# Expert groups rounded up to 128 slots in a routed feed-forward kernel: 68 tiles for 71, the last four split between two experts

**Profiler page.** One profiled execution on the slowest core, in us unless ns is written; L12 is line 12 of the kernel. 1 busy time (PEld: TensorE's weight loads), 2 busy tenths in 40 slices (PEclk: granted clock), 3 DMA queues, 4 the chain that ended last, 5 costly groups with the idle time before them and its releaser, 6 DMA issues.

```text
span 532.5 us, 11777 instructions
## 1 busy us (share of the span) xinstructions
PE 440.7 (83%) x3964; PEld 333.8 (63%) x3964; DVE 330.6 (62%) x798; ACT 226.6 (43%) x496; POOL 298.6 (56%) x315
## 2 busy tenths in 40 slices
PE   2889989205469999999999998989889898989945
PEld 2757749104457777777777776666666676656645
DVE  2712477989946667766666776666656566656413
ACT  1675305592024444444444444444443444434303
POOL 5100014000177777777777777777777777777720
PEclk9999979556869999999999999999999999999988
DMA  8900102107155445455444544344444444457349
GB/s 174 225 21 2 48 10 118 67 0 335 44 192 166 156 167 177 172 173 171 171 159 161 162 167 171 128 173 147 151 161 143 161 140 172 139 161 199 113 165 322
DMA packets 48812, 78.38 MB, mean 147 GB/s; under 512 B 21200, under 2 KB 30928, under 8 KB 48400
## 3 DMA queue, kind: packets, MB, share of 16 engines
q1 hardware_dynamic: 36576, 61.19, 32.6%
q0 software_dynamic: 9344, 14.69, 11.0%
q10 hardware_dynamic: 2864, 2.14, 1.3%
HBM read 22.81 MB, written 13.30 MB: 68 GB/s over the span
## 4 chain that ended last, share of the span: by engine, by line
PE 42%; POOL 26%; issue 9%; DVE 8%; DMA 7%; ACT 5%; ACTq 1%; POOLq 0%; DVEq 0%
PE ps L1152 16%; POOL y_rows_of_picks L452 12%; POOL loop_mem L446 12%; PE ps L1165 10%; ACT arena L566 4%; DMA loop_mem<-token_rows,gather_idx 3%; PE ps L1131 3%; PE ps L1077 2%; DMA g_mat<-y_rows_of_picks 2%; PE ps L1137 2%; PE ps L1039 2%; DMA wo_d<-L_conv_Wo_dram 2%; PE ps L1155 1%; DVE arena L693 1%; PE ps L1026 1%
## 5 line engine op out<-in xcount | busy, mean ns | idle before, releaser
L446 POOL DMA_INDIRECT loop_mem<-token_rows,gather_idx x142 | 139.6, 983 | 91.8 <-DVE gather_idx L832 48.8
L1152 PE MATMUL ps<-x_tile,w_ring 64*128 64x256 f32 x1420 | 174.2, 389 | 0.0
L452 POOL DMA_INDIRECT y_rows_of_picks<-loop_mem,scatter_idx x142 | 140.1, 987 | 43.3 <-issue 40.3
L864 DVE TENSOR_TENSOR a_mat<-loop_mem,ps 128x512 f32<-128x512 f32 x142 | 97.7, 688 | 97.3 <-ACT loop_mem L581 93.2
L1152 PEld LDWEIGHTS ps<-x_tile,w_ring 64*128 64x128 f32 x1420 | 132.7, 188 | 40.0 <-issue 27.0
L581 ACT ACTIVATE loop_mem<-ps 128x512 f32<-128x512 f32 x142 | 84.8, 597 | 98.0 <-PE ps L1152 98.0
L1165 PE MATMUL ps<-a_mat,w_ring 128*64 128x256 f32 x852 | 107.6, 388 | 0.0
L591 ACT COPY y_both<-ps 128x256 f32<-128x256 f32 x71 | 26.4, 372 | 119.8 <-PE ps L1165 119.8
L1165 PEld LDWEIGHTS ps<-a_mat,w_ring 128*64 128x64 f32 x852 | 54.8, 136 | 32.4 <-issue 10.7
L1131 PE MATMUL ps<-ident,loop_mem 128*128 128x128 f32 x142 | 30.9, 299 | 27.2 <-DMA loop_mem<-token_rows,gather_idx 27.0
L847 DVE COPY x_tile<-ps 128x256 f32<-128x256 f32 x71 | 30.1, 424 | 24.4 <-PE ps L1137 19.7
(11 more groups left out here) (169 smaller groups left out, 456.4 us busy)
## 6 DMA issues: line engine op xcount, KB each, us to landing
w_ring<-w_all SPq DMA_DIRECT2D x71, 384.0 KB
w_ring<-w_all SPq DMA_DIRECT2D x71, 192.0 KB
token_rows<-arena SPq DMA_DIRECT2D x1, 4352.0 KB, 11.8
loop_mem<-L_ffn_w_dram SPq DMA_DIRECT2D x16, 160.0 KB
loop_mem<-token_rows,gather_idx POOLq DMA_INDIRECT x142
y_rows_of_picks<-loop_mem,scatter_idx POOLq DMA_INDIRECT x142
arena<-x_dram SPq DMA_DIRECT2D x4, 512.0 KB, 8.4
x_rows<-a_mat SPq DMA_DIRECT2D x1, 2048.0 KB, 6.3
```

Of the source, the lines that this page charges most:

```text
L446: g.indirect_dma_start(x_rows[j][:, q, :], None, rows_dram, bass.IndirectOffsetOnAxis(ap=gather_idx[:, t, q:q + 1], axis=0)).then_inc(m_x[ ...
L452: g.indirect_dma_start(y_dram, bass.IndirectOffsetOnAxis(ap=scatter_idx[:, t, q:q + 1], axis=0), y_rows[j][:, q * C:(q + 1) * C], None).th ...
L864: v.tensor_tensor(h, silu_buf[p], ps[:, 2 * p + 1, :], ALU.mult).then_inc(m_hd, 1)
L1152: ins = t_.matmul(ps[:, bank, c % 2 * TILE:(c % 2 + 1) * TILE], w13_ring[j % RING][k, c * P:(c + 1) * P], x_tile[j % RING][k, :], start=Tr ...
```

**Timings so far.**

- time, median of 3 runs (lowest, highest): 531.12 us (530.33, 533.36)
- time of the profiled execution, and its span: 534.31 us, 532.5 us
- mean granted TensorE clock: 0.934
- busy: TensorE matmul, weight load: 440.7 us (83%), 333.8 us (63%)
- busy: VectorE, GpSimd, ScalarE: 330.6 us, 298.6 us, 226.6 us
- GpSimd L446, 142 gathers: 139.6 us busy, 983 ns each
- GpSimd L452, 142 scatters: 140.1 us busy, 987 ns each
- TensorE L1152, 1420 matmuls of 256 columns: 174.2 us busy
- TensorE L1165, 852 matmuls of 256 columns: 107.6 us busy
- chain that ended last: TensorE 42%, GpSimd 26%, issue 9%, VectorE 8%, DMA 7%

**Reference program.**

```python
def _L0_ffn_ref(x, router_w, w1, w2, w3):
    ...
    logits = flat @ router_w.T
    probs = jax.nn.softmax(logits, axis=-1)
    topk_probs, topk_idx = jax.lax.top_k(probs, TOP_K)
    topk_probs = topk_probs / (jnp.sum(topk_probs, axis=-1, keepdims=True) + 1e-09)
    onehot = jax.nn.one_hot(topk_idx, N_EXPERTS, dtype=flat.dtype)
    gates = jnp.einsum('nk,nke->ne', topk_probs, onehot)
    h1 = jnp.einsum('nc,ehc->neh', flat, w1)
    h3 = jnp.einsum('nc,ehc->neh', flat, w3)
    h = jax.nn.silu(h1) * h3
    y = jnp.einsum('neh,ech->nec', h, w2)
    out = jnp.einsum('ne,nec->nc', gates, y)
...
x = x + _L0_conv_ref(_ln_c(x), ...)
t = t + _L0_ffn_ref(_ln_t(t), L0_ffn_router_w, L0_ffn_w1, L0_ffn_w2, L0_ffn_w3)
```

**Patch.** Each expert's picks are rounded up to 128 slots (a half of a tile) in place of 256. An expert's full tiles of 256 come first; an odd half goes, counted from the end, into one of the eight halves of the last four tiles, which may so hold two experts. Tiles fall from 71 to 68. The last four tiles ("mixed") always load two ring slots, one for each half, and their matmuls take 128 columns at a time where the others take 256. The routing code computes the new slots, and an expert for each half; its table of experts is now made after the gather indices. Apart from that, VectorE alone makes the four copies that pair up x, of which ScalarE made one.

```diff
-NT = (K * N - E) // TILE + E
+NT = -(-((K * N - E) // P + E) // NQ)
+MIXED = E // 2
...
-            def load_ring(t, j):
-                e = sp.value_load(tile_expert[0:1, bass.ds(t, 1)], min_val=0, max_val=E - 1)
-                sp.dma_start(w13_ring[j][:, :], w13_all[:, bass.ds(e, 1), :].rearrange("p a n -> p (a n)")).then_inc(m_w[j], 16)
-                sp.dma_start(w2_ring[j][:, :, :].rearrange("p j c -> p (j c)"),
-                             w2_all[:, bass.ds(e, 1), :, :].rearrange("p a j c -> p (a j c)")).then_inc(m_w[j], 16)
+            def load_ring(i, slot):
+                e = sp.value_load(half_expert[0:1, bass.ds(i, 1)], min_val=0, max_val=E - 1)
+                sp.dma_start(w13_ring[slot][:, :], w13_all[:, bass.ds(e, 1), :].rearrange("p a n -> p (a n)")).then_inc(m_w[slot], 16)
+                sp.dma_start(w2_ring[slot][:, :, :].rearrange("p j c -> p (j c)"),
+                             w2_all[:, bass.ds(e, 1), :, :].rearrange("p a j c -> p (a j c)")).then_inc(m_w[slot], 16)
 
             load_ring(0, 0)
             sp.wait_ge(m_x[0], NQ * 16)
             for j in range(1, RING):
-                load_ring(j, j)
+                load_ring(NQ * j, j)
             for j in range(RING, UNROLL):
                 sp.wait_ge(m_y, j - RING + 1)
-                load_ring(j, j % RING)
+                load_ring(NQ * j, j % RING)
             with sp.Fori(1, ROUNDS - 1) as r:
                 for j in range(UNROLL):
                     sp.wait_ge(m_y, r * UNROLL + (j - RING + 1))
-                    load_ring(r * UNROLL + j, j % RING)
-            for j in range(LAST):
-                sp.wait_ge(m_y, (ROUNDS - 1) * UNROLL + (j - RING + 1))
-                load_ring((ROUNDS - 1) * UNROLL + j, j % RING)
+                    load_ring(r * (UNROLL * NQ) + NQ * j, j % RING)
+            for t in range(NT - MIXED, NT):
+                for q in range(NQ):
+                    slot = NQ * (t % 2) + q
+                    sp.wait_ge(m_y, NT - MIXED - RING + slot + 1 if t < NT - 2 else t - 1)
+                    load_ring(NQ * t + q, slot)
...
-            act.wait_ge(s_x[1], 32)
-            a.copy(x_pairs[:, HH // 2:HH, 1, :], x_in[:, 1, HH // 2:HH, :]).then_inc(s_xpa, 1)
...
-            for b in range(B):
-                v.tensor_copy(x_pairs[:, 0:HH // 2, b, :], x_in[:, b, 0:HH // 2, :]).then_inc(s_xp, 1)
+            for q in range(2):
+                dve.wait_ge(s_x[q], 32)
+                hs = slice(q * HH // 2, (q + 1) * HH // 2)
+                for b in range(B):
+                    v.tensor_copy(x_pairs[:, hs, b, :], x_in[:, b, hs, :]).then_inc(s_xp, 1)
...
-            tiles, ends, start, base = (exp_n[:, i, :] for i in range(4))
+            odd, pairs, odd_upto, ends, start, full_base, down, base = (exp_n[:, i, :] for i in range(8))
+
+            def per_expert(ap):
+                return ap.unsqueeze(1).to_broadcast([P, H, E])
+
             dve.wait_ge(s_cnt, 2)
-            link(v.tensor_tensor(more[:, :, :], ps[:, 2, E:2 * E].unsqueeze(2).to_broadcast([P, E, N // TILE]),
-                                 j_tile[:, :].unsqueeze(1).to_broadcast([P, E, N // TILE]), ALU.is_gt))
-            link(v.reduce_sum(tiles, more[:, :, :], axis=AX_X))
-            link(v.tensor_tensor_scan(ends, tiles, zeros[:, 0:E], 0.0, ALU.add, ALU.add))
-            link(v.tensor_tensor(start, ends, tiles, ALU.subtract))
+            link(v.tensor_scalar(count_i[:, 0, :], ps[:, 2, E:2 * E], float(P - 1), None, ALU.add))
+            v.tensor_scalar(count_i[:, 1, :], count_i[:, 0, :], P.bit_length() - 1, 1, ALU.logical_shift_right, ALU.bitwise_and)
+            link(v.tensor_scalar(count_i[:, 2, :], count_i[:, 0, :], P.bit_length(), None, ALU.logical_shift_right))
+            link(v.tensor_copy(exp_n[:, 0:2, :], count_i[:, 1:3, :]))
+            v.tensor_tensor_scan(odd_upto, odd, zeros[:, 0:E], 0.0, ALU.add, ALU.add)
+            link(v.tensor_tensor_scan(ends, pairs, zeros[:, 0:E], 0.0, ALU.add, ALU.add))
+            link(v.tensor_tensor(start, ends, pairs, ALU.subtract))
+            link(v.scalar_tensor_tensor(start, odd, -0.5, start, ALU.mult, ALU.add))
+            v.tensor_scalar(full_base, start, float(TILE), None, ALU.mult)
             link(v.scalar_tensor_tensor(base, start, float(TILE), ps[:, 2, 0:E], ALU.mult, ALU.add))
-            link(v.scalar_tensor_tensor(offs, incl, -1.0, base.unsqueeze(1).to_broadcast([P, H, E]), ALU.add, ALU.add))
+            link(v.scalar_tensor_tensor(down, odd_upto, float(P), full_base, ALU.mult, ALU.add))
+            v.scalar_tensor_tensor(offs, incl, -1.0, per_expert(ps[:, 2, 0:E]), ALU.add, ALU.add)
+            link(v.scalar_tensor_tensor(down, down, float(-NHI * P), odd, ALU.add, ALU.mult))
+            v.scalar_tensor_tensor(shifted, offs, float(P), per_expert(down), ALU.is_lt, ALU.mult)
+            link(v.scalar_tensor_tensor(incl, incl, -1.0, per_expert(base), ALU.add, ALU.add))
+            link(v.tensor_tensor(offs, incl, shifted, ALU.subtract))
...
+            odd_more = free[:, 0:E * E].rearrange("p (s e) -> p s e", e=E)
+            mixed_f, is_mixed = free[:, 64:64 + E], free[:, 128:128 + E]
+            half_f = cand.rearrange("p h e -> p (h e)")[:, 0:NHI]
+            link(v.tensor_tensor(odd_more, odd_upto.unsqueeze(1).to_broadcast([P, E, E]),
+                                 rank_e[:, :].unsqueeze(2).to_broadcast([P, E, E]), ALU.is_lt))
+            v.tensor_copy(half_f.rearrange("p (t q) -> p t q", q=NQ), tile_f.unsqueeze(2).to_broadcast([P, NT, NQ]))
+            link(v.reduce_sum(mixed_f, odd_more, axis=AX_X))
+            link(v.tensor_scalar(is_mixed, mixed_f, float(E), None, ALU.is_lt))
+            link(v.tensor_tensor(mixed_f, mixed_f, half_f[:, NHI - E:NHI], ALU.subtract))
+            link(v.tensor_tensor(mixed_f, mixed_f, is_mixed, ALU.mult))
+            link(v.tensor_tensor(half_f[:, NHI - E:NHI], half_f[:, NHI - E:NHI], mixed_f, ALU.add))
+            v.tensor_copy(half_expert[:, :], half_f).then_inc(s_te, 1)
...
-            def hidden(r, j, p, first):
+            def hidden(r, j, p, first, mixed):
                 if p == 0:
                     pe.wait_ge(m_xc, r * UNROLL + j + 1)
-                    pe.wait_ge(m_w[j % RING], r * 64 + 32 * (j // RING) + 32)
+                    if mixed:
+                        for q in range(NQ):
+                            pe.wait_ge(m_w[NQ * (j % 2) + q], r * 64 + 32 * (j // 2) + 32)
+                    else:
+                        pe.wait_ge(m_w[j % RING], r * 64 + 32 * (j // RING) + 32)
                 if not (first and j == 0):
                     pe.wait_ge(m_hd, r * (UNROLL * PAIRS) + (PAIRS * (j - 1) + p + 1))
                 for c in (2 * p, 2 * p + 1):
-                    for half in range(2):
-                        k = slice(half * C, (half + 1) * C)
-                        bank = 2 * p + half
-                        if c < CH:
-                            ins = t_.matmul(ps[:, bank, c % 2 * TILE:(c % 2 + 1) * TILE], w13_ring[j % RING][k, c * P:(c + 1) * P],
-                                            x_tile[j % RING][k, :], start=True, stop=True)
-                        else:
-                            ins = t_.matmul(ps[:, bank, TILE:TILE + HALF], w13_ring[j % RING][k, TAIL_AT:W13],
+                    if c < CH:
+                        for q in range(NQ if mixed else 1):
+                            w13 = w13_ring[NQ * (j % 2) + q if mixed else j % RING]
+                            tokens = slice(q * P, (q + 1) * P) if mixed else slice(0, TILE)
+                            for half in range(2):
+                                k = slice(half * C, (half + 1) * C)
+                                ins = t_.matmul(ps[:, 2 * p + half, c % 2 * TILE:(c % 2 + 1) * TILE][:, tokens], w13[k, c * P:(c + 1) * P],
+                                                x_tile[j % RING][k, tokens], start=True, stop=True)
+                    else:
+                        for half in range(2):
+                            w13 = w13_ring[NQ * (j % 2) + half if mixed else j % RING]
+                            k = slice(half * C, (half + 1) * C)
+                            ins = t_.matmul(ps[:, 2 * p + half, TILE:TILE + HALF], w13[k, TAIL_AT:W13],
                                             x_tile[j % RING][k, half * HALF:(half + 1) * HALF], start=True, stop=True)
                 ins.then_inc(m_h, 1)
 
-            def y_out_of(r, j, jb, later):
+            def y_out_of(r, j, jb, later, mixed):
                 pe.wait_ge(m_hd, r * (UNROLL * PAIRS) + PAIRS * j)
                 if later:
                     pe.wait_ge(m_ys, r * UNROLL + j - 1)
                 for c in range(NCH):
                     half = slice(C * (c % 2), C * (c % 2) + C)
-                    ins = t_.matmul(ps[half, 6, 0:TILE], w2_ring[jb % RING][:, c, :],
-                                    h_buf[jb % 2][c // 2][:, c % 2 * TILE:(c % 2 + 1) * TILE],
```

(55 more changed lines are left out.)

**Estimate beforehand.** GpSimd was taken to bound the tile loop. From 531.1 us, 15.4 came off, 20 was added for the tail (25 less 5 of slack) and 0.6 for routing: about 536, predicted as 535.5 us, range 528 to 541.

**Effect.** Change in run time: +1.4%.

The kernel after takes 538.39 us (median of 4 runs, 536.42 to 541.39) against 530.93 us (median of 4, 530.33 to 533.36): a ratio of 1.0137, 95% interval 1.0076 to 1.0197, so 4.0 to 10.5 us more. The profiled execution of after took 537.33 us (span 535.5 us); that of before took 534.31 us (span 532.5 us), 3 us above its kernel's median.

A forecast was written before the change was run, and what follows sets the result against it.

The forecast's parts named there:

- the gain from three tiles fewer: GpSimd's queue in the tile loop: four issues of 1.28 us a tile, so three tiles fewer take out 15.4 us.
- the ring: Last four tiles: second to fourth mixed tiles wait for slots freed by the w2 product directly ahead, 4 + 6 + 6 = 16 us.
- The landing: Weight copies of the mixed tiles: a copy of like size lands in 3.0 us, part of each ring stall.
- The start of the second slot's copies: Ring loads of a mixed tile: the second slot's load starts 2.2 us behind the first's.
- the price of the narrow matmuls: TensorE, last four tiles: 128-column matmuls at 0.10 us each add about 2.4 us a tile, some 9 us in all.
- the slack: End of the loop: GpSimd is behind TensorE, so TensorE may finish about 5 us later for nothing.
- Routing and pairing: VectorE: new routing operations some 2.8 us, 0.6 left after waits and shorter one-hots; pairing x at most another 0.5 us.

**Why the prediction was right in its sum, with one term wrong and one missing.**

The forecast was 535.5 us, range 528 to 541, slower by over 0.5% the likeliest; measured were 538.39 us against 530.93 us.

**Main cause.** The last four tiles (the mixed tiles) load two ring slots each from a ring of four, so the second, third and fourth of them wait for a slot that the tile directly ahead frees only when it ends. TensorE stood still 4.43 + 7.03 + 6.64 = 18.1 us for those weight copies. It then ran those tiles at a granted clock of 0.74, 0.68 and 0.66 where it had 1.00 ahead of the waits, some 6 us more. GpSimd's shorter queue gave back only 14.6 us. With four more ring slots and nothing else changed, the kernel took 519.54 us, 2.5% less than the kernel before beside it (533.65 us): the waits are what turned a gain into a loss.

**Right: the gain from three tiles fewer.** The prediction took 15.4 us out of GpSimd's queue (twelve indirect DMAs of 1.28 us). The trace shows 14.6 us from the first gather to the last tile's first gather. Some 0.8 us was lost where the third gather took 1.77 us in place of 0.95 while VectorE built a one-hot table of 128x1088 values.

**Right: the ring.** Forecast were stalls of 4, 6 and 6 us, 16 in all; 18.1 were measured. The landing was right (3.0 us forecast; 3.1, 3.0 and 2.9 us from the last issue to the first matmul), with some luck: the 3.0 us were those of copies of 341 KB that come from a tensor in DRAM, where the ring's come from a buffer on the core and are 384 and 192 KB. The 0.6 us between the issues of a slot's two copies were not counted. The start of the second slot's copies was a little short, 2.7 and 2.4 us behind the first's where 2.2 was taken.

**Wrong: the price of the narrow matmuls.** The prediction said that matmuls of 128 columns cost 0.10 us each, so a mixed tile takes about 2.4 us longer, 9 in all. (Its own figures give 2.6 a tile, and it took 2.8 us for a full tile's w1/w3 matmuls where the trace of before has 2.65, from 484.95 to 487.60 us.) At the full clock 40 of them took 2.50 us, 0.06 us each, where 20 of 256 columns took 2.43; 24 w2 matmuls of half width took 1.58 us where 12 took 1.51. They cost under 0.15 us a tile. The step that failed divided the 0.41 us span of four weight loads by four. In the row it was read from, the loads came behind 256-column matmuls and seem paced by them: behind narrow ones the same four took 0.31 us. The matmuls show the same trap, 0.39 us for four of which each alone lasts 0.27 us: the span of this short group is mostly the latency of one.

**What stood in its place: the clock.** From its first w1/w3 matmul to its next transposes the first mixed tile took 2.65 us (461.86 to 464.51), and the three behind a wait took 4.28, 4.67 and 4.86 us, 5.9 us more together. With the matmuls of the mixed tiles as wide as those of the other tiles but the waits kept, the kernel took 540.39 us, 1.6% over the kernel before beside it where the change as it stands lost 1.4%, and 20 wide matmuls took 4.64 us after a wait against 2.43. With the waits gone, the narrow ones took 2.50 us in all four tiles. This term was missing from the prediction, and it stood by chance near the size of the wrong one: 18.1 + 5.9 = 24 us measured, where 16 + 9 = 25 was forecast.

The Trainium skill, "TensorE: Matmul & The Clock Gate", section "Part 1: The HAM clock gate (the "warmup" mystery)", says that a gate grants TensorE full or half clock by how busy it has been. The trace agrees: windows inside the mixed tiles show 1.00 and 0.50, and the drops come with the waits of 4.4 to 7.0 us, the first just after its wait (1.00 from 470 to 471 us, 0.50 from 472), the second while TensorE still stood still (0.50 from 482 to 484.5 us).

**Right: the slack.** GpSimd's queue ran some 5 us behind TensorE at the end, so 24 us of delay on TensorE became 19.2 us at the last scatter (26.88 us before, 46.05 after, from the last tile's first gather). Without the waits that stretch was 26.89 us again. The net of the two effects is 19.2 - 14.6 = 4.6 us.

**Routing and pairing.** Forecast were 0.6 us for the new routing code and at most 0.5 us, left out of the sum, for VectorE pairing x alone. Before, VectorE waited 0.94 us for ScalarE ahead of the one-hots of the sort; after, it did not wait. ScalarE's rows ended at 117.79 us, and VectorE went on at 118.73 us, so the new routing cost about 0.9 us there; eight shorter one-hots gave back 0.4 us. The kernel before with the pairing alone changed measured 0.5 to 4.5 us slower, so that was probably underpriced. From the last scatter to the end this kernel and the one with wide matmuls, which both have the waits, took 24.27 us each and the three traces without the waits 22.74 to 23.28, another 1 to 1.5 us that nothing in the prediction stood for. With the 4.6 us above, these come to the measured 4.0 to 10.5 us; their shares are not settled, since the start to the first gather varied by 5 us (141.74 to 146.64) among executions with identical code there.

**What to carry to other kernels.**

When an item of work starts to need two buffers of a ring sized for one, count how many items ahead a load can still start; here it fell from two tiles to none, and a saving of 14.6 us was set against 24 us on TensorE, 19.2 of them at the last scatter. Price a stall of TensorE with the slower matmuls behind it, not with its own length alone: here 18 us of waits made the work behind them 6 us longer. Take the cost of one matmul from a long run of them at a known clock, never from the span of four.

**What was not expected of the hardware.**

Matmuls of 64 rows by 128 columns of weights that alternate between the two row halves cost next to nothing when the moving side is cut from 256 to 128 columns and their number doubles: 2.50 us for 40 against 2.43 for 20 at the full clock. The 40 weight loads took 2.31 us, 0.058 us each, where 20 had taken 2.03. The Trainium skill, "TensorE: Matmul & The Clock Gate", section "LDWEIGHTS (loading the stationary operand)", sets the time of a load by its columns, 1/1.2 ns each; an estimate by that page is 107 ns for 128. The trace has 182 ns at the least for one load and a pace of 58 ns in this stream, so here the loads overlapped, and the pace is what priced the tile.

A gather issued by GpSimd took 1.77 us in place of 0.95 when VectorE's 1.28 us operation on 128x1088 values ran beside it (start 144.03 us, gather 144.38 us); gathers at 149.28 and 146.07 us took 1.76 us in two other executions with that code. The third gather took 0.95 and 0.96 us in the two traces with the table of half the size (0.74 us), which ended before that gather began. The Trainium skill, "SBUF — State Buffer", section "SBUF: two separate sides", says that VectorE and GpSimd share a pair of SBUF ports under an exclusive lock; the trace is in line with that and doesn't prove it, as no run moved that operation alone.
